# Cross attention of a fused transformer kernel: w1 term and 257th context row on VectorE, row maximum taken earlier, resident buffers moved in SBUF

### What is the reference?

```python
def _L0_xattn_ref(encoder_hc, decoder_hq, w_sim, b_sim, W_qv, b_qv):
    w1, w2, w3 = (w_sim[:d], w_sim[d:2 * d], w_sim[2 * d:])
    Sim = (encoder_hc @ w1)[:, :, None] + (decoder_hq @ w2)[:, None, :] + jnp.einsum('bid,bjd->bij', encoder_hc * w3, decoder_hq) + b_sim[0]
    A = jax.nn.softmax(Sim, axis=2)
    hq_hat = jnp.einsum('bij,bjd->bid', A, decoder_hq)
    Batt = jax.nn.softmax(jnp.max(Sim, axis=2), axis=1)
    hc_bar = jnp.einsum('bi,bid->bd', Batt, encoder_hc)[:, None, :]
    hc_hat = jnp.broadcast_to(hc_bar, encoder_hc.shape)
    feats = jnp.concatenate([encoder_hc, hq_hat, encoder_hc * hq_hat, encoder_hc * hc_hat], axis=-1)
    return feats @ W_qv + b_qv
...
x = x + _L0_xattn_ref(_layernorm(x, axis=-1), ctx_1024, ...)
x = x + _L0_attn_ref(_layernorm(x, axis=-1), ...)
x = x + _L0_ffn_ref(_layernorm(x, axis=-1), ...)
```

### What was edited?

The w1 term becomes a VectorE dot product over the normalized tile. The 257th context row is loaded to all 32 partitions of each sequence, scaled on VectorE, and added when VectorE (before: ScalarE) evicts hq. Row maximum and exponentials of the next tile are issued ahead of the end of this tile. The bar matmuls take batt (32 columns) as the stationary operand, in four column groups, and one transpose follows. `mean_var` of 128 bytes a partition moves ahead of x, r_hi and r_lo; `feats_hi` and `feats_lo` come first in the frame. In the feed-forwards a memset moves from GpSimd to VectorE, and two semaphores are merged.

```diff
+        feats_hi = fr.sbuf("feats_hi", [P, FEAT_CHUNKS, P], F32R)
+        feats_lo = fr.sbuf("feats_lo", [P, FEAT_CHUNKS, P], F32R)
         ctxT = [fr.sbuf(f"ctxT{i}", [P, DC, PER_TILE, CTX]) for i in range(2)]
...
-        ctxR = [fr.sbuf(f"ctxR{i}", [PER_TILE, D]) for i in range(2)]
+        ctxR = [fr.sbuf(f"ctxR{i}", [P, D]) for i in range(2)]
...
+            def load_ctxR(t, par):
+                for b in range(PER_TILE):
+                    sp.dma_start(ctxR[par][b * SEQ:(b + 1) * SEQ, :],
+                                 dram["ctxR"][bass.ds(t, 1), b].rearrange("o d -> (o d)").partition_broadcast(SEQ)).then_inc(ctxR_in[par], 16)
...
@@ tensor
-                for c in range(DC):
-                    last = pe.matmul(ps_p[:, w1_at:w1_at + 1], hcT[par][:, c, :], w_sim[:, 0, c:c + 1],
-                                     start=c == 0, stop=c == DC - 1)
...
-                pe.wait_ge(rest_done, t + 1)
+                pe.wait_ge(probs_done, t + 1)
...
-                pe.transpose(ps_p[0:PER_TILE, CTX_CHUNKS * P:(CTX_CHUNKS + 1) * P], probs_rest[:], ident[:]).then_inc(probsT_ps, 1)
...
-                pe.matmul(ps_hq[:], probsT_rest[:], ctxR[par][:], start=False, stop=True).then_inc(hq_ps, 1)
...
-                    last = pe.matmul(ps_m[:, 4 * c:4 * c + 4], xn[par][:, c * P:(c + 1) * P], batt[:], start=True, stop=True)
-                last.then_inc(bar_ps, 1)
+                    last = pe.matmul(ps_m[c * SEQ:(c + 1) * SEQ, 0:P], batt[:], xn[par][:, c * P:(c + 1) * P], start=True, stop=True)
+                last.then_inc(barT_ps, 1)
                 if not last_tile:
                     similarities(t + 1, 1 - par)
+                pe.wait_ge(barT_done, t + 1)
+                pe.transpose(ps_m[:, P:2 * P], barT[:], ident[:]).then_inc(bar_ps, 1)
@@ scalar
+            def exponentials(t):
+                act.wait_ge(neg_max_done, t + 1)
+                act.activation(probs[:], ps_sim[:, 0:CTX], ACT.Exp, bias=neg_max[:], accum_out=row_sum[:]).then_inc(probs_done, 1)
...
-                act.wait_ge(hq_ps, t + 1)
-                act.activation(hq[:], ps_hq[:], ACT.Copy, scale=row_rec[:]).then_inc(hq_done, 1)
...
                 split_hi(t, par, 1, first)
+                act.wait_ge(barT_ps, t + 1)
+                act.activation(barT[:], ps_m[:, 0:P], ACT.Copy).then_inc(barT_done, 1)
+                if not last_tile:
+                    exponentials(t + 1)
@@ vector
+                dve.tensor_tensor_reduce(hq[:], xn[par][:], w1_row[:], 1.0, 0.0, ALU.mult, ALU.add, accum_out=w1_dot[:]).then_inc(dot_done, 1)
...
+            def highest(t):
+                dve.wait_ge(sim_done, t + 1)
+                dve.tensor_reduce(neg_max[:], ps_sim[:, 0:CTX], AX.X, ALU.max, negate=True).then_inc(neg_max_done, 1)
+                dve.wait_ge(neg_max_done, t + 1)
+                dve.wait_ge(dot_done, t + 1)
+                dve.scalar_tensor_tensor(top[:], w1_dot[:], b_sim[:], neg_max[:], ALU.add, ALU.subtract).then_inc(top_step, 1)
...
+                dve.wait_ge(ctxR_in[par], 32 * (t - par) + 64)
+                dve.wait_ge(rec_done, 2 * t + 1)
+                dve.tensor_scalar(ctxR[par][:], ctxR[par][:], probs[:, CTX - 1:CTX], row_rec[:], ALU.mult, ALU.mult).then_inc(last_done, 1)
                 if not last_tile:
                     norm(t + 1, 1 - par)
...
+                dve.wait_ge(last_done, t + 1)
+                dve.wait_ge(hq_ps, t + 1)
+                dve.scalar_tensor_tensor(hq[:], ps_hq[:], row_rec[:], ctxR[par][:], ALU.mult, ALU.add).then_inc(hq_done, 1)
...
                 split_lo(t, par, 1)
+                if not last_tile:
+                    highest(t + 1)
@@ feed_forwards, build
-        def _(pool):
-            for h in range(2):
-                nc.gpsimd.memset(left_outT[h][:], 0.0).then_inc(s["leftT_zero"], 1)
...
+            for h in range(2):
+                dve.memset(left_outT[h][:], 0.0)
...
         keep = {
+            "mean_var": fr.sbuf("x2_mean_var", [P, TILES, 2]),
             "x": fr.sbuf("x_res", [P, TILES, D]),
             "r_hi": fr.sbuf("r_hi", [P, FEAT_CHUNKS, D], F32R),
             "r_lo": fr.sbuf("r_lo", [P, FEAT_CHUNKS, D], F32R),
-            "mean_var": fr.sbuf("x2_mean_var", [P, TILES, 2]),
```

More of the change, by code:

```diff
@@ L107, in cross_attention @@
                 fr.sbuf("ctxN1", [P, PER_TILE, CTX_CHUNKS, D])[:]]
-        ctxR = [fr.sbuf(f"ctxR{i}", [PER_TILE, D]) for i in range(2)]
+        ctxR = [fr.sbuf(f"ctxR{i}", [P, D]) for i in range(2)]
+        w1_row = fr.sbuf("w1_row", [P, D])
+        w1_dot = fr.sbuf("w1_dot", [P, 1])
         hcT = [fr.sbuf(f"hcT{i}", [P, DC, P]) for i in range(2)]
         feats = fr.sbuf("feats", [P, FEAT_CHUNKS - DC, P])
-        feats_hi = fr.sbuf("feats_hi", [P, FEAT_CHUNKS, P], F32R)
-        feats_lo = fr.sbuf("feats_lo", [P, FEAT_CHUNKS, P], F32R)
         xn = [fr.sbuf(f"xn{i}", [P, D]) for i in range(2)]
@@ L116, in cross_attention @@
         probs = fr.sbuf("probs", [P, CTX])
-        probs_rest = fr.sbuf("probs_rest", [P, PER_TILE])
         probsT = fr.sbuf("probsT", [P, CTX_CHUNKS, P])
-        probsT_rest = fr.sbuf("probsT_rest", [PER_TILE, P])
         b_qv = fr.sbuf("b_qv", [P, D])
@@ L122, in cross_attention @@
         b_sim = fr.sbuf("b_sim", [P, 1])
-        seq_of = fr.sbuf("seq_of", [P, PER_TILE])
+        seq_of = fr.sbuf("seq_of", [P, SEQ])
         stats = fr.sbuf("stats", [P, 6])
@@ L137, in cross_attention @@
         top_rec = fr.sbuf("top_rec", [P, 1])
-        batt = fr.sbuf("batt", [P, PER_TILE])
+        batt = fr.sbuf("batt", [P, SEQ])
+        barT = fr.sbuf("barT", [P, P])
         bar = fr.sbuf("bar", [P, DC, PER_TILE])
@@ L158, in cross_attention @@
         ctxN_in = [fr.sem(f"ctxN_in{i}") for i in range(2)]
+        ctxR_in = [fr.sem(f"ctxR_in{i}") for i in range(2)]
         attn_w_in = fr.sem("attn_w_in")
@@ L173, in cross_attention @@
         probs_done = fr.sem("probs_done")
-        rest_done = fr.sem("rest_done")
+        last_done = fr.sem("last_done")
+        dot_done = fr.sem("dot_done")
         probsT_ps = fr.sem("probsT_ps")
@@ L183, in cross_attention @@
         batt_done = fr.sem("batt_done")
+        barT_ps = fr.sem("barT_ps")
+        barT_done = fr.sem("barT_done")
         bar_ps = fr.sem("bar_ps")
@@ L189, in cross_attention @@
         quarter_used = fr.sem("quarter_used")
-        out_done = fr.sem("out_done")
         rec_done = fr.sem("rec_done")
-        bias_done = fr.sem("bias_done")
         x_done = fr.sem("x_done")
@@ L199, in cross_attention @@
         wq_raw = [halves[q // 2][:, q % 2 * DC * D:(q % 2 + 1) * DC * D].rearrange("p (k n) -> p k n", n=D) for q in range(QUARTERS)]
-        w1_at = CTX_CHUNKS * P + P
         def raw(q, par):
@@ L213, in _ @@
             sp.dma_start(b_qv[:], dram["b_qv"].partition_broadcast(P)).then_inc(small_in, 16)
+            sp.dma_start(w1_row[:], dram["w1_row"].partition_broadcast(P)).then_inc(small_in, 16)
             def load_ctxT(t, par):
@@ L219, in load_ctxN @@
                 sp.dma_start(ctxN[par], dram["ctxN"][bass.ds(t, 1)].rearrange("o p b c d -> p (o b) c d")).then_inc(ctxN_in[par], 16)
-                sp.dma_start(ctxR[par][:], dram["ctxR"][bass.ds(t, 1)].rearrange("o b d -> (o b) d")).then_inc(ctxN_in[par], 16)
+            def load_ctxR(t, par):
+                for b in range(PER_TILE):
+                    sp.dma_start(ctxR[par][b * SEQ:(b + 1) * SEQ, :],
+                                 dram["ctxR"][bass.ds(t, 1), b].rearrange("o d -> (o d)").partition_broadcast(SEQ)).then_inc(ctxR_in[par], 16)
             load_ctxT(0, 0)
             load_ctxN(0, 0)
+            load_ctxR(0, 0)
             for q in range(QUARTERS):
@@ L238, in _ @@
             load_ctxN(1, 1)
+            load_ctxR(1, 1)
             load_x(3)
@@ L245, in _ @@
                     load_ctxN(2 * pair + par + 2, par)
+                    sp.wait_ge(hq_done, 2 * pair + par + 1)
+                    load_ctxR(2 * pair + par + 2, par)
             sp.wait_ge(hq_ps, TILES - 1)
@@ L266, in _ @@
         def _(pe):
-            pe.wait_ge(small_in, 16 * 5)
+            pe.wait_ge(small_in, 16 * 6)
             def project(t, par, q, first=False):
@@ L291, in similarities @@
                         rows = slice(b * SEQ, (b + 1) * SEQ)
-                        pe.matmul(ps_sim[rows, 0:CTX], sim_w[:, c, rows], ctxT[par][:, c, b, :],
-                                  start=c == 0, stop=c == DC - 1)
-                for c in range(DC):
-                    last = pe.matmul(ps_p[:, w1_at:w1_at + 1], hcT[par][:, c, :], w_sim[:, 0, c:c + 1],
-                                     start=c == 0, stop=c == DC - 1)
+                        last = pe.matmul(ps_sim[rows, 0:CTX], sim_w[:, c, rows], ctxT[par][:, c, b, :],
+                                         start=c == 0, stop=c == DC - 1)
                 last.then_inc(sim_done, 1)
@@ L304, in tile @@
                     project(t - 1, 1 - par, 1)
-                pe.wait_ge(rest_done, t + 1)
```

(60 more changed lines are left out.)

### Where does the old version spend its time?

The page is one execution under the profiler, slowest core; times in us unless marked ns, Lnnn a source line. Parts: engine busy times, 40 slices in busy tenths (PEclk is TensorE's granted clock), DMA queues, the critical chain, the costliest instruction groups (busy, mean ns, idle before and its releaser), DMA issues.

```text
span 2546.8 us, 35269 instructions
## 1 busy us (share of the span) xinstructions
PE 2426.8 (95%) x13486; PEld 1964.2 (77%) x13504; DVE 1633.6 (64%) x2612; ACT 1113.2 (44%) x1699; POOL 52.9 (2%) x31
## 2 busy tenths in 40 slices
PE   5999968989985999999999999999999999999999
PEld 3676758888875788888888888888888888777777
DVE  6544547877875655656556577665566565866764
ACT  3333333333334545454545363535354535445452
POOL 0000001101110000000000000000000000000000
PEclk8999989999996999999999999999999999999999
DMA  8555510000001111111111111111111111111211
GB/s 348 237 214 203 227 57 25 10 10 10 18 34 65 58 63 50 67 50 62 46 58 46 59 42 62 42 58 46 58 46 59 42 63 42 58 46 48 78 42 42
DMA packets 46162, 184.06 MB, mean 72 GB/s; under 512 B 6272, under 2 KB 6528, under 8 KB 41920
## 3 DMA queue, kind: packets, MB, share of 16 engines
q1 hardware_dynamic: 46016, 182.02, 20.2%
HBM read 173.61 MB, written 8.39 MB: 71 GB/s over the span
## 4 chain that ended last, share of the span: by engine, by line
PE 67%; DVE 2%; ACT 0%; issue 0%; DMA 0%; SPq 0%; DVEq 0%
PE ff_ps_down L83 12%; PE ff_ps_down L85 12%; PE ff_ps_down L84 12%; PE ff_ps_up L83 10%; PE ff_ps_up L85 10%; PE ff_ps_up L84 10%; PE ff_ps_lead L1264 1%; PE ff_ps_lead L1256 0%; PE ff_ps_up L1284 0%; PE ff_ps_up L1264 0%; DVE r_lo L1684 0%; DMA ff_stage<-x_scratch 0%; DVE ff_best_at L1670 0%; PE ff_ps_down L1264 0%; PE ff_ps_up L1256 0%
## 5 line engine op out<-in xcount | busy, mean ns | idle before, releaser
L83 PE MATMUL ff_ps_up<-r_hi,ff_up_hi 128*128 128x512 f32 x1120 | 455.8, 407 | 12.1 <-ACT ff_stage L1481 11.3
L85 PE MATMUL ff_ps_up<-r_hi,ff_up_lo 128*128 128x512 f32 x1120 | 444.7, 397 | 0.0
L84 PE MATMUL ff_ps_up<-r_lo,ff_up_hi 128*128 128x512 f32 x1120 | 444.1, 396 | 0.0
L83 PE MATMUL ff_ps_down<-ff_down_hi,ff_hid_hi 128*128 128x512 f32 x864 | 340.5, 394 | 0.0
L84 PE MATMUL ff_ps_down<-ff_down_lo,ff_hid_hi 128*128 128x512 f32 x864 | 337.4, 390 | 0.0
L85 PE MATMUL ff_ps_down<-ff_down_hi,ff_hid_lo 128*128 128x512 f32 x864 | 337.3, 390 | 0.0
L1760 DVE SCALAR_TENSOR_TENSOR x_res<-ff_ps_down,ff_share,x_res 128x512 f32<-128x512 f32 x256 | 191.7, 749 | 192.6 <-PE ff_ps_down L85 190.3
L1741 DVE TENSOR_TENSOR ff_hid_lo<-ff_stage,ff_hid_hi 128x512 fp32r<-128x512 f32 x320 | 220.4, 689 | 139.7 <-ACT ff_stage L1501 139.2
L83 PEld LDWEIGHTS ff_ps_up<-r_hi,ff_up_hi 128*128 128x128 f32 x1120 | 212.4, 190 | 61.8 <-issue 11.3
L85 PEld LDWEIGHTS ff_ps_up<-r_hi,ff_up_lo 128*128 128x128 f32 x1120 | 211.6, 189 | 51.0
L84 PEld LDWEIGHTS ff_ps_up<-r_lo,ff_up_hi 128*128 128x128 f32 x1120 | 212.1, 189 | 48.8
(11 more groups left out here) (273 smaller groups left out, 4302.7 us busy)
## 6 DMA issues: line engine op xcount, KB each, us to landing
passing<-up_w SPq DMA_DIRECT2D x80, 512.0 KB, 3.6
passing<-down_w SPq DMA_DIRECT2D x80, 512.0 KB, 3.7
xa_ctxT<-ctxT SPq DMA_DIRECT2D x16, 2056.0 KB, 8.0
passing<-ctxN SPq DMA_DIRECT2D x8, 2048.0 KB
xa_ctxN<-ctxN SPq DMA_DIRECT2D x8, 2048.0 KB
passing<-attn_w SPq DMA_DIRECT2D x6, 1024.0 KB, 5.2
x_res<-x SPq DMA_DIRECT2D x4, 1024.0 KB, 12.0
x_scratch<-la_xn SPq DMA_DIRECT2D x8, 512.0 KB, 2.8
```

Of the source, the lines that this page charges most:

```text
L83: pe.matmul(out, w_hi, m_hi, start=first, stop=False, skip_group_check=resumed)
L84: pe.matmul(out, w_hi, m_lo, start=False, stop=False, skip_group_check=resumed)
L85: return pe.matmul(out, w_lo, m_hi, start=False, stop=last, skip_group_check=resumed)
```

### How fast was the old version?

| | before |
|---|---|
| median of 3 runs | 2549.37 us |
| profiled execution | 2548.61 us, span 2546.8 us |
| PE busy | 2426.8 us (95%) |
| DVE (VectorE) busy | 1633.6 us (64%) |
| ACT (ScalarE) busy | 1113.2 us (44%) |
| mean granted clock of PE | 0.979 |
| HBM read | 173.61 MB |

### What happened to the run time?

Faster: a run takes 2.2% less time than it did.

The changed kernel takes 2494.24 us (median of 4 runs, 2488.63 to 2499.5) against 2548.63 us (4 runs, 2545.22 to 2551.1): ratio 0.9784, 95% interval 0.9771 to 0.9798, 54 us less. The profiled execution has a span of 2492.2 us.

What follows compares the result with a forecast made beforehand. PE was taken to bound the cross attention, except at the start. From 2549.4 us, 34 us for its slots and 10 us for the shift of r_hi and r_lo were subtracted, giving about 2506 us, range 2484 to 2524.

Steps and rivals of the forecast that it cites:

- 34, 10 and 0 us for the three: Forecast savings: 34 us in cross attention, 10 us in feed-forwards from the shift of r; no term for linear attention.
- The cross attention gives back PE slots: 2.7 us a tile by their starts, 34 us in all.: Cross attention: w1 0.89, ctxR 1.05, bar 0.43, transpose 0.1, earlier maximum about 0.25 us a tile; 34 us in all.
- The 0.1 to 0.2 us that quarter 1 was to lose waiting for its low part: Cross attention, each tile: quarter 1 wants feats_lo earlier, which eats some 0.1 to 0.2 us of the 2.7 us.
- The 4 us taken off for the first tiles: Cross attention: fifteen tiles at 2.55 would be 38 us; the first partly wait for data, so 34 us.
- VectorE takes on 2 us of work a tile without stalling PE; loads rise to 261 GB/s.: Cross attention: half-idle VectorE does dot, scaling and hq eviction under PE's projections; loads stay below the 343 GB/s reached.
- Products that read r could lose 4 to 5 ns each, 22 us, given half a chance.: Feed-forwards: if address slows products reading r, shifting r_hi and r_lo saves about 22 us; half a chance, so 10 us.
- the cross attention's products from r show 390 at the same place: Cross attention: products reading r at the same address take 390 ns, the reason the address term got only half a chance.
- The rest of the kernel stays as it is.: Unwritten: the sum subtracts only the cross attention and r-shift terms, with nothing for linear attention.
- It ends slower if barT and the hq eviction stall PE by over 1.5 us each a tile.: Cross attention: the barT wait and hq eviction behind the x update stall PE; about 2558 us; slower given 0.02.

### Why was the prediction right, and where its steps missed?

The forecast was 2506 us (2484 to 2524); measured were 2494.24 us. Three things make up the 54 us: 37.5 us less in the cross attention, 26.2 us less in the feed-forwards from the placement of buffers, and 9.1 us given back in the linear attention. With only the cross attention changed the kernel took 2519.71 us (29.1 less than before), with only the 128 bytes of mean_var moved 2525.31 us (23.5 less). The forecast had 34, 10 and 0 us for the three. That its sum came within 12 us is partly luck: without the loss in the linear attention, which it did not foresee, the time would have been about 2485 us, at the edge of the range.

- *The cross attention gives back PE slots: 2.7 us a tile by their starts, 34 us in all.* Right in mechanism and nearly in size. From one tile's start to the next it fell from 19.27 to 16.53 us, and the stage by 37.5 us. The pair of matmuls on ctxR gave 1.05 us; w1 and bar together gave 0.91 + 0.88 and cost 0.25 + 0.16, so 1.38; the transpose of the 257th row and the earlier maximum gave 0.36. With the w1 matmuls put back beside the new code the tile took 17.32 us and the stage 11.0 us more, which shows that a slot there is time. The 0.1 to 0.2 us that quarter 1 was to lose waiting for its low part did not appear, and that is most of the 3.5 us between forecast and measurement: 2.55 us a tile were counted, 2.74 came. The 4 us taken off for the first tiles, which wait for data, were nearly right: 15 x 2.74 is 41, and 37.5 came.
- *VectorE takes on 2 us of work a tile without stalling PE; loads rise to 261 GB/s.* Right: in a window of 50 us DVE was busy 34.05 us, the loads ran at 273 GB/s, and PE was busy all 50.
- *Products that read r could lose 4 to 5 ns each, 22 us, given half a chance.* The size was right and the weighing wrong. Moving the 128 bytes of mean_var ahead of x, r_hi and r_lo alone gave 23.5 us (2525.31 us, ratio 0.9915), and 26.2 us of the whole change lie behind the first up product. The half chance came from the failing step "the cross attention's products from r show 390 at the same place": it took the address of one operand as the candidate and saw it refuted by a product at the same address. What counts is in the main the difference between the moving and the stationary operand. In the cross attention r and the features both lay 128 bytes past a multiple of 256, so nothing was lost; in the feed-forwards r did and the stationary buffers did not. With the operands of all these products at 128 the kernel took 2491.56 us, as fast as with all at 0. With r at 0 and the features at 128 the cross attention's products rose from 228.2 to 232.5 ns and the stage by 2.9 us.
- *The rest of the kernel stays as it is.* This step was never written out, and it was wrong by 9.1 us. The linear attention did the same work in 470.8 us in place of 461.7; PE was busy 396.00 in place of 391.46 us, and the mean granted clock was 0.91 in place of 0.93. PE pauses there between chunks. In the changed kernel a second pause of 1.6 us, in which the trace shows nothing that PE waits for, comes nine matmuls behind one of these, and 0.4 us into it the clock fell to 1.2 GHz for some 7 us; the kernel before has no such pause and stayed at 2.4 GHz there. All six kernels with the changed kernel's PE instructions ahead of this stage have the pause and took 464.7 to 470.8 us, whatever their addresses and also with 13.2 us of idle delay ahead; all five with other PE instructions ahead (the kernel before among them) lack it and took 457.3 to 461.7 us. So 48 more products ahead of the stage cost 10.2 us and left the total at 2494.56 us. That the pause brings the clock down fits all six, but no run varied it by itself, and why PE pauses is open. These stage times are of one execution each.
- *It ends slower if barT and the hq eviction stall PE by over 1.5 us each a tile.* The barT transpose took its place with no gap between matmuls, at 0.16 us, and hq was ready before its transposes in the steady tiles. By the prediction's own terms two stalls of 1.5 us in 16 tiles come to 2506 + 48 = 2554 us, not 2558.

Why the two operands disturb each other is not settled. In these streams the weights for the next product load (0.19 us) while the present one runs. Up products between whose starts neither VectorE nor ScalarE worked were 232.4 ns apart before and 226.7 after; those with no DMA packet under way were 233.3 and 227.6 ns apart. So neither the other engines nor DMA are needed for the loss. The Trainium skill, page "SBUF — State Buffer", section "Who interferes with whom", says of contention between engines that "PE and ACT never wait on anyone". These numbers do not contradict it, as the loss needs no second engine. The Trainium skill, page "TensorE: Matmul & The Clock Gate", section "Step-by-step: what each phase is for", says that loading the next tile's weights takes no SBUF read bandwidth from the running matmul. Here the time of a product did depend on where both operands lie, 227 ns with a difference of 0 or 256 bytes and 232 to 233 ns with 128; whether it is their reads that collide, no run shows. The Trainium skill, in the same page's section "Back-to-back issue gap", gives N / 2.4 + 2.5 ns for an isolated matmul, an estimate of 216 ns for 512 columns, and 131 ns for a sustained stream; this case's stream of fp32r products measured 227 ns, and the measurement decides.

### What carries over to other kernels?

When two groups of the same matmul shape differ by a per cent, compare the SBUF addresses of moving and stationary operands modulo 256 as a pair; padding of 128 bytes was worth 23.5 us here, over thousands of saturated products. In a stage where PE is never idle, slots read from start to start add up to the gain (2.74 us a tile here), except in the first tiles, where PE still waits for data. Then look at the stages that were not touched: the same linear attention took up to 13.5 us more or less with other PE instructions ahead of it, as much as the gain looked for. So a small gain or loss in an earlier stage can vanish in the total, and only the stage's own time shows it. Compare the pauses of the engine, marked "issue", matmul by matmul before putting such a shift down to the clock.

### What did the runs show of the hardware that was not expected?

- In the feed-forwards, sustained fp32r products of 512 columns at 2.4 GHz start 227 ns apart on average when the addresses of moving and stationary operand are equal modulo 256, and 232 to 233 ns apart when they differ by 128; by 64, 229.5 to 230.4 ns. Both at 0, both at 128, or 256 apart gave the same 227 ns.
- With 256 columns the difference cost nothing: in the linear attention, products with r as the stationary operand started 120.3 ns apart with a difference of 128 (before) and 121.3 ns with none (after).
- With r 64 bytes off, products between two other buffers that were equal modulo 256 rose as well, from 227.1 to 229.4 ns on average, and with r 128 off to 228.2 ns. This has no explanation here.
- With 1840 matmuls of PE ahead of the linear attention PE stood still for 1.6 to 2.2 us at its 1498th matmul there, in six kernels of six; with 1864, 1888, 1968 or 2000 ahead it did not, in five of five.
- The same linear attention took between 457.3 and 470.8 us in these profiles, with a mean granted clock of 0.94 and 0.91.
- Eleven microseconds of PE work in the cross attention, put back alone, changed the total from 2494.24 to 2493.78 us.
